# A channel-mixing kernel: direct stores by row quarter and half of the channels, direct loads by units into four slots

## The edit

Each piece of direct rows (256 KB for each row quarter) was stored as 16 transfers, one per channel, from four neighbouring partitions. It is now stored as eight, one per row quarter and half of the channels, each from eight partitions four apart. The direct rows were loaded by piece, four transfers of 256 KB into one of two slots. They are now loaded by unit, four transfers of 128 KB into one of four slots, and TensorE waits for each unit.

```diff
-PIECE_STORES = C * 16
+SLOTS_IN = 4
+PIECE_STORES = 2 * Q * 16
@@
-        direct_loaded = [sem(f"direct_loaded{k}") for k in range(2)]
+        direct_loaded = [sem(f"direct_loaded{k}") for k in range(SLOTS_IN)]
@@
-        def load_rows(eng, at_block, kk, rr):
-            eng.dma_start(piece_side(mixed_flat, LOWER, kk, rr),
-                          direct_dram(x, at_block, kk, rr)).then_inc(direct_loaded[kk % 2], 16)
+        def unit_rows(t, at_block, k, rr):
+            r, s = at_block
+            return t[:, bass.ds(r * B + (rr * M_BLOCK + k * M_UNIT), M_UNIT), bass.ds(s * B, B)]
+
+        def unit_slot(t, base, k, rr):
+            lo = unit_cols(k)
+            return t[base + rr:base + H:Q, lo:lo + UNIT].rearrange("p (m s) -> p m s", s=B)
+
+        def load_rows(eng, at_block, k, rr):
+            eng.dma_start(unit_slot(mixed_flat, LOWER, k, rr), unit_rows(x, at_block, k, rr)).then_inc(direct_loaded[k % SLOTS_IN], 16)
@@
-            for kk in range(2):
+            for k in range(SLOTS_IN):
                 for rr in range(Q):
-                    load_rows(sp, first, kk, rr)
+                    load_rows(sp, first, k, rr)
@@
-                piece_mixed = [p * UNITS + (2 * kk + 2) for kk in range(PIECES)]
+                unit_mixed = [p * UNITS + (k + 1) for k in range(UNITS)]
                 if not isinstance(p, int):
-                    piece_mixed = [sp.snap(sp.to_reg(n)) for n in piece_mixed]
-                for kk in range(PIECES // 2 if last else PIECES):
-                    sp.wait_ge(mixed, piece_mixed[kk])
+                    unit_mixed = [sp.snap(sp.to_reg(n)) for n in unit_mixed]
+                for k in range(UNITS - SLOTS_IN if last else UNITS):
+                    sp.wait_ge(mixed, unit_mixed[k])
                     for rr in range(Q):
-                        if kk < PIECES // 2:
-                            load_rows(sp, here, kk + 2, rr)
+                        if k + SLOTS_IN < UNITS:
+                            load_rows(sp, here, k + SLOTS_IN, rr)
                         else:
-                            load_rows(sp, following, kk - 2, rr)
+                            load_rows(sp, following, k + SLOTS_IN - UNITS, rr)
@@
             def store_piece(at_block, kk):
-                r, s = at_block
-                for c in range(C):
-                    rows = out[c, bass.ds(r * B, B), bass.ds(s * B, B)].rearrange("(q m) s -> q m s", q=Q)[:, kk * 2 * M_UNIT:(kk + 1) * 2 * M_UNIT, :]
-                    slot = result[UPPER + c * Q:UPPER + (c + 1) * Q, (kk % 2) * PIECE:(kk % 2 + 1) * PIECE]
-                    pool.dma_start(rows, slot.rearrange("p (m s) -> p m s", s=B)).then_inc(direct_stored[kk % 2], 16)
+                for rr in range(Q):
+                    for cs in (slice(0, C8), slice(C8, C)):
+                        pool.dma_start(direct_dram(out, at_block, kk, rr)[cs], piece_side(result, UPPER, kk, rr)[cs]).then_inc(direct_stored[kk % 2], 16)
@@
-                    if k % 2 == 0:
-                        pe.wait_ge(direct_loaded[(k // 2) % 2], p * (2 * PIECE_DMAS) + (k // 4 + 1) * PIECE_DMAS)
+                    pe.wait_ge(direct_loaded[k % SLOTS_IN], p * (2 * PIECE_DMAS) + (k // SLOTS_IN + 1) * PIECE_DMAS)
```

## What the kernel has to compute

```python
# x: (1, 16, 2048, 2048) float32; weights: (15, 16, 16); bias: (15,)
def _gn(v, G=8, eps=1e-5):
    g = v.reshape(B_, G, C_ // G, H_, W_)
    m = jnp.mean(g, axis=(2, 3, 4), keepdims=True)
    s = jnp.var(g, axis=(2, 3, 4), keepdims=True)
    return ((g - m) / jnp.sqrt(s + eps)).reshape(v.shape)

def _L0_conv_ref(X, weights, bias):
    # for each of the 15 set partitions of (row in, column in, row out, column out):
    # X as it is, X transposed, its diagonal, row sums, column sums or total,
    # placed back by the indices, divided by N for each index summed away
    for i, blocks in enumerate(PARTITIONS):
        Yi = _basis_apply(X, weights[i], blocks, eye_n, ones_n)   # mixes channels with weights[i] (c, o)
        Y = Yi if Y is None else Y + Yi
    return Y + jnp.sum(bias)

out = x + _L0_conv_ref(_gn(x), L0_conv_weights, L0_conv_bias)
```

## Baseline

| | |
|---|---|
| median of 3 runs | 2966.89 us (2959.13 to 2970.05) |
| the profiled execution's own time | 2944.65 us |
| its span | 2943.0 us |
| VectorE, TensorE, GpSimd, ScalarE busy | 81%, 67%, 58%, 44% |
| DMA | 842.34 MB, mean 286 GB/s |
| direct stores, direct loads | 2304 of 64 KB, 576 of 256 KB |

### Profiler output for the unedited kernel

One profiled execution on the slowest core, in us unless ns is written; L12 is line 12 of the kernel. 1 busy time (PEld: TensorE's weight loads), 2 busy tenths in 40 slices (PEclk: granted clock), 3 DMA queues, 4 the chain that ended last, 5 costly groups with the idle time before them and its releaser, 6 DMA issues.

```text
span 2943.0 us, 31570 instructions
## 1 busy us (share of the span) xinstructions
PE 1977.9 (67%) x5594; PEld 686.1 (23%) x5594; DVE 2398.3 (81%) x2102; ACT 1287.0 (44%) x2840; POOL 1699.0 (58%) x2756
## 2 busy tenths in 40 slices
PE   5666666665767667666676676666766776777775
PEld 0000000012322222222232222222222222222222
DVE  7777777768898999998998999999999997555553
ACT  5566566652443333434344334333433343444443
POOL 0000000002687777877777787877877788666777
PEclk7666666667888888887887887888887888888888
DMA  9999999997799999999999999999999999999997
GB/s 404 421 421 421 421 422 422 421 354 147 208 277 259 279 269 243 271 266 266 265 279 250 265 270 273 275 277 263 269 266 274 259 296 267 221 221 216 219 205 125
DMA packets 571652, 842.34 MB, mean 286 GB/s; under 512 B 178190, under 2 KB 473102, under 8 KB 538766
## 3 DMA queue, kind: packets, MB, share of 16 engines
q1 hardware_dynamic: 202384, 428.17, 43.8%
q0 software_dynamic: 220160, 270.38, 36.3%
q10 hardware_dynamic: 148990, 142.68, 16.3%
HBM read 570.75 MB, written 268.44 MB: 285 GB/s over the span
## 4 chain that ended last, share of the span: by engine, by line
issue 48%; DMA 21%; ACT 11%; POOL 6%; ACTq 5%; POOLq 3%; PE 3%; DVE 1%; SPq 1%; DVEq 0%
DMA turned<-in_x 12%; DMA out<-result 7%; ACT mixed_in L404 6%; POOL out L340 5%; ACTq L262 4%; ACT result L456 4%; POOLq L340 3%; PE psum L542 2%; DMA mixed_in<-in_x 2%; POOL out L344 1%; SPq L257 1%; ACT mixed_in L399 1%; DVE mixed_in L634 0%; POOLq L344 0%; PE psum L548 0%
## 5 line engine op out<-in xcount | busy, mean ns | idle before, releaser
L340 POOL DMA_DIRECT2D out<-result x2304 | 1435.2, 623 | 1095.8 <-ACT result L456 782.7
L542 PE MATMUL psum<-mixed_in,mix 128*128 128x512 f32 x2304 | 1296.6, 715 | 698.7 <-ACT result L456 461.6
L456 ACT ACTIVATE result<-psum,per_row_now 128x256 f32<-128x256 f32 x2304 | 862.5, 502 | 1208.2 <-DMA out<-result 733.6
L634 DVE STREAM_TRANSPOSE mixed_in<-turned 64x2048 f32<-64x2048 f32 x288 | 1058.0, 3674 | 7.1
L733 DVE STREAM_TRANSPOSE turned<-result 64x2048 f32<-64x2048 f32 x224 | 824.3, 3680 | 117.4 <-ACT result L456 71.3
L542 PEld LDWEIGHTS psum<-mixed_in,mix 128*128 128x128 f32 x2304 | 514.5, 231 | 1361.5 <-issue 1238.2
L489 PE MATMUL psum<-turned,result 128*32 128x512 f32 x2048 | 424.2, 918 | 217.0 <-DMA turned<-in_x 217.0
L589 DVE BATCH_NORM_STATS2 result<-turned 128x6 f32<-128x512 f32 x640 | 394.6, 679 | 0.0
L344 POOL DMA_DIRECT2D out<-turned x448 | 263.7, 589 | 140.8 <-issue 120.2
L548 PE MATMUL psum<-along_now,spread 96*128 96x512 bf16 x1152 | 297.0, 379 | 7.3 <-ACT along_now L432 7.3
L399 ACT ACTIVATE mixed_in<-turned 128x2048 bf16<-128x2048 f32 x96 | 183.3, 1910 | 229.7 <-DMA turned<-in_x 229.7
(11 more groups left out here) (94 smaller groups left out, 111.8 us busy)
## 6 DMA issues: line engine op xcount, KB each, us to landing
turned<-in_x SPq DMA_DIRECT2D x256, 1024.0 KB, 14.3
mixed_in<-in_x SPq DMA_DIRECT2D x576, 256.0 KB, 9.7
out<-result POOLq DMA_DIRECT2D x2304, 64.0 KB, 6.7
turned<-in_x ACTq DMA_DIRECT2D x544, 256.0 KB, 10.5
out<-turned POOLq DMA_DIRECT2D x448, 256.0 KB, 7.5
turned<-in_x SPq DMA_DIRECT2D x32, 256.0 KB, 11.5
result<-in_weights ACTq DMA_DIRECT2D x31, 1.0 KB, 5.9
result<-in_consts SPq DMA_DIRECT2D x1, 290.5 KB, 5.3
```

The costliest lines, as they stand in the source:

```text
L340: pool.dma_start(rows, slot.rearrange("p (m s) -> p m s", s=B)).then_inc(direct_stored[kk % 2], 16)
L456: one = nc.scalar.activation(result[:, lo:lo + B], banks[:, m, :], ACT.Identity, bias=per_row_now[:, par, k * M_UNIT + m:k * M_UNIT + m + 1])
L542: nc.tensor.matmul(banks[j], mix[:, :], mixed_flat[:, lo:lo + BANK], start=True, stop=False, skip_group_check=True)
L634: v.transpose(unit_side(mixed_flat, UPPER, k), unit_strips(UPPER, par, k)).then_inc(turned_ready, 1)
```

## On the chip

Run time went down by 4.3%.

The changed kernel takes 2836.94 us (median of 4 runs, 2831.4 to 2838.63), the kernel before 2963.01 us on the same chip: ratio 0.957, interval 0.954 to 0.960, faster by 126 us. The profiled execution has a span of 2834.5 us against 2943.0, so the two traces are 108.5 us apart. One trace shown further down, that of the new stores alone, is of a slow execution (2985.4 us, where the median of that kernel is 2949.09), so its waits are read for their size only.

A forecast was written before the change was run, and what follows sets the result against it. The prediction saw a ring of waits around DMA, led by ScalarE waiting for direct stores, with VectorE's transposes as floor. Savings of 80 us (pair blocks) and 40 us (diagonal blocks) took 2967 to 2847, said as 2850 us, range 2760 to 2950.

The forecast's parts named there:

- pair term: 28 pair blocks after the statistics pass: each from 63.3 to about 60.5 us, limited by the transposes; 28 x 2.8 = 80 us.
- diagonal term: Eight diagonal blocks: ScalarE waits 7.4 us each of 21 times; some 5 us per block should go, 40 us.
- fewer issues on GpSimd free the half of `result` about 5.5 us sooner: Direct stores: issue time goes by count, so eight issues take 5.5 us instead of 11.06 for 16.
- 18 us from the first issue to the free half: Direct store of a piece before the change: 16 issues take 11.06 us, and it lands 6.7 us after the last.
- The step that failed: Direct loads in units: starting one unit earlier and on half a piece removes most of TensorE's 29.4 us wait, little in sum.
- this start on half a piece: TensorE on direct loads: it can start on half a piece, which with earlier loads takes most of the 29.4 us.
- its share would fall or its rate rise: DMA, 1050 to 1700 us: with fewer transfers for the same bytes, its 97% should fall or its 265 GB/s rise.
- The way to the other side: SyncE's 32 load issues per block: at 2.1 us each a block takes 67 us, the kernel 3110 us; chance of slower 0.09.
- The floor: Pair blocks: VectorE's 16 transposes of 3.67 us make 58.8 us per block, limiting it at about 60.5 us.

## Afterwards

### Why the prediction held, and which of its steps did not

- **The time.** Forecast were 2850 us in a range of 2760 to 2950, measured 2836.94 us, ratio 0.957. The forecast sum was 80 us from the pair blocks and 40 from the diagonal ones. The traces show 49 us (1762 to 1713 us for 28 blocks, 1.75 each where 2.8 were forecast) and 61 us (474 to 413 us, 7.6 for each of the eight diagonal blocks where 5 were forecast). The pair term was too large and the diagonal term too small, and by luck the two errors nearly cancelled: 110 us for 120. The medians differ by 126 us and the traces by 108.5, as the profiled execution of the kernel before took 2944.65 us, less than its median of 2963.01.
- **The main cause: direct stores issued in half the time, so that `result` comes free earlier, together with TensorE starting on one unit.** The step that fewer issues on GpSimd free the half of `result` about 5.5 us sooner was right, and a little small. A piece's issues went from 11.06 to 5.47 us, the half came free 6.7 us sooner, and ScalarE's wait for the store went from 733.6 to 278.9 us over the span. The forecast counted 18 us from the first issue to the free half; from ScalarE's last write it was 23.0 us, as GpSimd came to a ready piece only 4.0 us later (1.1 us in the changed kernel). With the changed transfers kept but a short pause after each issue, so that a piece took 11.2 us again, the kernel took 2966.3 us, ratio 1.011 to the kernel before, with 714.4 us of that wait: the whole gain was gone, though every transfer was still 128 KB. That is more than 16 issues cost with the same loads (ratio 0.990), so the pause cost something of its own, and the run sizes the gain only roughly.
- **The step that failed: the loads by unit would take away at most a small wait of 29.4 us in 650 and count for little in the sum.** In place of that the stores' gain hangs on them. With the new stores alone the kernel took 2949.1 us, ratio 1.003: ScalarE's wait for stores fell, but TensorE's wait for direct loads rose from 203.3 to 641.5 us over the span. With the new loads alone the ratio was 0.990. Both together make 0.957, some 107 us more than the product of the two. The wait of 29.4 us was small while the store's longer wait ruled the same ring (the slots of `mixed_in`, PSUM and `result`, each of which waits for the next to come free). With quicker stores it was the next one in line, and I priced it as if it stood by itself.
- **What in the loads matters.** Not the earlier issue: with both units of a piece's loads issued as late as before, the ratio was 0.962. Not the smaller transfer: with that, the late issue and TensorE waiting for a whole piece, it was 1.000, with 708.5 us of waits for loads. What decided between these two was TensorE's wait by unit: by piece it stood with the first unit's data there, which landed 6.4 us before the second's on average. The forecast named this start on half a piece, but without a size. An early issue with a wait for the whole piece was not run.
- **DMA.** That its share would fall or its rate rise held: in the 650 us of pair blocks the share went from 0.97 to 1.00 and the rate from 265 to 277 GB/s. But the reason given, fewer transfers for the same bytes, was not the cause. The kernel with the pauses had the changed kernel's 95246 packets under 512 B and moved 284 GB/s over the span, no more than the 286 of before: the rate followed the time. The Trainium skill, "DMA: Bandwidth & Descriptors", section "Measured (HBM→SBUF, 128 partitions, SWDGE, issued from GpSimd)", says to batch transfers, and its table has the rate of a load rise with its size. Carried over to these stores, doubling them from 64 to 128 KB would pay by itself; the run with the pauses, at ratio 1.011, does not bear that out in this kernel.
- **The loads when stores burst.** With the new stores alone a direct load of 256 KB landed in 12.3 us (median), not 9.7. With loads of 128 KB it was 9.1 us in the changed kernel and 8.0 with the pauses put between the same stores. The Trainium skill, same page, section "Queues, rings and completion order", has each DMA engine take turns between the queues it has work for. By that rule a quicker burst of stores delays loads but does not stop them, and the traces agree with 8.0 to 9.1 us; that the turns are the mechanism no run here shows by itself.
- **The way to the other side** was 32 load issues per block, at 2.1 us each behind a crowded queue, and 3110 us. It did not come: in the pair blocks an issue took 0.92 us on average (it was 1.50), so 30 us for the 32 of a block, half of its 61.2 us.
- **The floor.** The forecast let the transposes, 58.8 us of a pair block, limit it at 60.5 us; for the 1.7 us between the two it gave no reason. The block came to 61.2 us, with VectorE busy for 58.5; VectorE is at 96% in the stretch of 650 us. So the pair blocks had little more to give.

What stays open: why a block of pairs still takes 2.7 us more than the transposes, why the pauses cost more than the 16 issues did, and how the cost splits between the ring's remaining waits.

### What to carry to other kernels

In a ring of buffers the wait that shows a small total may be the next limit behind the large one: price both together, and test each half of a two-part change alone before believing either. The time for which a buffer is held by its store counts from its last write to the last landing, with the wait for a busy GpSimd in it, so the number of issues on GpSimd can matter more than the bytes. When data comes in several transfers, let the consumer wait for the part that it uses first: here that wait alone decided between ratio 1.000 and 0.962.

### What the runs showed of the hardware that was not expected

- DMA's busy share was 0.97 to 1.00 in the pair blocks of the kernel before and of the changed one, at 265 and 277 GB/s. A share near one did not mark a limit: with the same transfers and packets, a share of 0.99 went with 263 GB/s when TensorE waited by piece, and 0.98 with 275 when it waited by unit.
- The duration of a load's issue on SyncE went with the form of the stores on another queue more than with their number: in the pair blocks 1.50 us before and 1.53 us with the new loads alone (16 stores from four neighbouring partitions), but 0.88 us with 16 stores from partitions four apart, and 0.65 to 0.92 us in the kernels with eight such stores (means). It decided no time here: with 16 stores the shorter issues went with the slower kernel (0.998 against 0.990). The cause was not looked for.
- GpSimd needs about 0.6 us for a store's issue whatever its size: 0.62 us for 64 KB, 0.60 for 128 KB, 0.59 for 256 KB. With the new stores alone the packets under 512 B fell from 178190 to 86030. An estimate from these totals, which takes 16 for each of the other transfers, is 64 for a store of 64 KB and 48 for one of 128 KB. Having 95246 of them in place of 178190 had no gain of its own in the kernel with the pauses.
